# A decoder layer on one core: the first batch's norm and transposition inside the last scan step, and the projection blocks of the latents between those of the last context tile

### What is the reference?

```python
x = _layernorm(x + _L0_attn_ref(x, ...))        # selective scan over the 256 tokens, 16 states per channel
x = _layernorm(x + _L0_xattn_ref(x, ctx, ...))  # 32 query heads, 8 key/value heads, keys of context and x
x = _layernorm(x + _L0_ffn_ref(x, ...))         # 8 experts, top 2
# inside the attention:
kv = jnp.concatenate([context, latents], axis=1)
k = rms_norm((kv @ Wk).reshape(...), k_norm_w)
v = (kv @ Wv).reshape(...)
```

### What does the change do?

It moves work and adds none. On DVE the norm of batch 0 goes behind quarter 28, its low split to right behind quarter 31, and the last context tile's low halves of the keys ahead of those of its values and of the norm of batch 1. On PE the transposition of batch 0 goes ahead of the key blocks of context tile 7, the first latent tile's keys ahead of that tile's last value block, and the second latent tile's keys ahead of the transposition of batch 1. On ACT the high split of batch 0 and the squares of tile 7 go ahead of the last `y_evac`. `KV_AT` gives the number of each block in PE's new order, for ACT's waits.

```diff
+KV_ORDER = [(j, blk) for j in range(CT + TT) for blk in range(4)]
+KV_ORDER.remove((CT - 1, 3))
+KV_ORDER.insert(4 * CT + 1, (CT - 1, 3))
+KV_AT = {jb: n + 1 for n, jb in enumerate(KV_ORDER)}
...
-                act.wait_ge(S["kv_mm"], 4 * j + blk + 1)
+                act.wait_ge(S["kv_mm"], KV_AT[j, blk])
...
+            act.wait_ge(S["xd_ready"], STEPS)
+            xT_high(0, False)
+            ctx_kv(QUARTERS)
             y_evac(STEPS - 1)
-            ctx_kv(QUARTERS)
+            ctx_k_high(QUARTERS + 2)
             ctx_kv(QUARTERS + 1)
-            ctx_k_high(QUARTERS + 2)
-            ctx_kv(QUARTERS + 3)
...
-            xT_high(0, False)
+            squares(0)
+            ctx_kv(QUARTERS + 3)
             kv_high(0)
+            squares(1)
             xT_high(1, False)
-            for t in range(1, TT):
+            kv_high(1)
+            for t in range(2, TT):
+                squares(t)
                 kv_high(t)
...
                 ctx_lows(Q)
+                if Q == 28:
+                    apply_norm(0)
...
+            xT_low(0)
             y_add(STEPS - 1)
             dve.wait_ge(S["r_ev"], NB * HC + 1)
             stats(1)
-            apply_norm(0)
-            apply_norm(1)
-            ctx_v_low(CT - 1, 0)
             k_low(CT - 1, 0, kvb[0])
             k_low(CT - 1, 1, kvb[1])
+            ctx_v_low(CT - 1, 0)
+            apply_norm(1)
             ctx_v_low(CT - 1, 1)
-            xT_low(0)
             kv_low(0)
             xT_low(1)
...
                     if at == 0:
+                        if r == CT - 1:
+                            pe.wait_ge(S["g_ready"], QUARTERS - 1)
+                            xT_transpose(0)
                         ctx_block(r, 0)
...
             ctx_block(CT - 1, 2)
-            ctx_block(CT - 1, 3)
...
             pe.wait_ge(S["g_ready"], QUARTERS)
-            xT_transpose(0)
             pe.wait_ge(S["xT_lo"], 2)
-            kv_products(0)
+            keys(0)
+            ctx_block(CT - 1, 3)
+            vals(0)
+            keys(1)
             pe.wait_ge(S["v_lo"], 2 * CT)
             xT_transpose(1)
-            kv_products(1)
+            vals(1)
             pe.wait_ge(S["xT_lo"], 4)
-            kv_products(2)
+            keys(2)
+            vals(2)
```

More of the change, by code:

```diff
@@ L579, in v_high @@
             def v_high(j, blk, dst, bank):
-                act.wait_ge(S["kv_mm"], 4 * j + 2 + blk + 1)
+                act.wait_ge(S["kv_mm"], KV_AT[j, 2 + blk])
                 act.activation(dst, bank, ACT.Copy).then_inc(S["v_hi"], 1)
@@ L620, in ctx_kv, with xT_high @@
                     ctx_v_high(r, 1)
+            def xT_high(m, wide):
+                for c in range(2):
+                    bank = xtb[m][c].rearrange("p (c t) -> p c t", c=2)
+                    part = (slice(None), slice(2 * c, 2 * c + 2), slice(m % 2 * SX, (m % 2 + 1) * SX))
+                    act.wait_ge(S["xT_tr"], 2 * m + c + 1)
+                    act.activation(xh[0][part], bank, ACT.Copy).then_inc(S["xT_hi"], 1)
+                for c in range(2 * wide):
+                    bank = xtb[m][c].rearrange("p (c t) -> p c t", c=2)
+                    act.wait_ge(S["xT_lo"], 2 * m + c + 1)
+                    act.activation(x2T[:, 2 * c:2 * c + 2, m % 2 * SX:(m % 2 + 1) * SX], bank, ACT.Copy)\
+                        .then_inc(S["xT_f"], 1)
             exps(0, 0)
@@ L639, in _, with squares @@
                 ctx_kv(Q)
+            act.wait_ge(S["xd_ready"], STEPS)
+            xT_high(0, False)
+            ctx_kv(QUARTERS)
             y_evac(STEPS - 1)
-            ctx_kv(QUARTERS)
+            ctx_k_high(QUARTERS + 2)
             ctx_kv(QUARTERS + 1)
-            ctx_k_high(QUARTERS + 2)
-            ctx_kv(QUARTERS + 3)
[L646 to L657, removed]
+            def squares(t):
+                for blk in range(2):
+                    k_square(t + CT, blk, kvp[blk])
             def kv_high(t):
                 j = t + CT
-                for blk in range(2):
-                    k_square(j, blk, kvp[blk])
                 v_high(j, 0, Vx[0][:, t, 0:512], kvp[2])
@@ L1142, in ctx_block, with xT_transpose @@
                          PC_K + 4 * blk if blk < 2 else PC_V + 4 * (blk - 2), kvb[blk])
+            def xT_transpose(m):
+                pe.wait_ge(S["ln_x"], 2 * m + 2)
+                for c in range(HC):
+                    for t in range(2):
+                        last = pe.transpose(xtb[m][c // 2][:, c % 2 * SX + t * P:c % 2 * SX + (t + 1) * P],
+                                            x1[:, m % 2 * 2 + t, c * P:(c + 1) * P], ident[:, :])
+                    if c % 2:
+                        last.then_inc(S["xT_tr"], 1)
             def split_groups(n):
@@ L1186, in _, with keys @@
             ctx_block(CT - 1, 2)
-            ctx_block(CT - 1, 3)
[L1189 to L1201, removed]
+            def keys(t):
                 j = t + CT
@@ L1205, in kv_products, with vals @@
                         pe.wait_ge(S["k_lo"], 2 * j + blk - 1)
-                    kv_block(j, blk, src, PC_K + 4 * blk, kvp[blk])
+                    kv_block(j, blk, lambda a, c: xh[a][:, c, t * P:(t + 1) * P], PC_K + 4 * blk, kvp[blk])
+            def vals(t):
+                j = t + CT
                 if t == 0:
@@ L1211, in kv_products @@
                         pe.wait_ge(S["v_lo"], 2 * j + blk - 1)
-                    kv_block(j, 2 + blk, src, PC_V + 4 * blk, kvp[2 + blk])
+                    kv_block(j, 2 + blk, lambda a, c: xh[a][:, c, t * P:(t + 1) * P], PC_V + 4 * blk, kvp[2 + blk])
             pe.wait_ge(S["g_ready"], QUARTERS)
-            xT_transpose(0)
             pe.wait_ge(S["xT_lo"], 2)
-            kv_products(0)
+            keys(0)
+            ctx_block(CT - 1, 3)
+            vals(0)
+            keys(1)
             pe.wait_ge(S["v_lo"], 2 * CT)
             xT_transpose(1)
-            kv_products(1)
+            vals(1)
             pe.wait_ge(S["xT_lo"], 4)
-            kv_products(2)
+            keys(2)
+            vals(2)
             def q_job(g, h, bank=PG):
@@ L1325, in slot @@
                     values(g, s, first)
-            kv_products(TT - 1)
+            keys(TT - 1)
+            vals(TT - 1)
             q_job(0, 0, q0b[0])
```

### What did one profiled run look like?

The page is one execution under the profiler, slowest core; times in us unless marked ns, Lnnn a source line. Parts: engine busy times, 40 slices in busy tenths (PEclk is TensorE's granted clock), DMA queues, the critical chain, the costliest instruction groups (busy, mean ns, idle before and its releaser), DMA issues.

```text
span 823.6 us, 15406 instructions
## 1 busy us (share of the span) xinstructions
PE 737.0 (89%) x5448; PEld 450.8 (55%) x5448; DVE 604.8 (73%) x997; ACT 473.9 (58%) x1054; POOL 396.5 (48%) x347
## 2 busy tenths in 40 slices
PE   5488788886998899999999799999999998989995
PEld 2144444553445566666666565766666666644442
DVE  4988999973336886777876767876976868447665
ACT  4848776743556675764774655774865766223221
POOL 2899999932412444234333404432540554038771
PEclk7799999999999999999999999999999999999998
DMA  7802651114336798597786966886875978811311
GB/s 237 336 1 51 167 90 27 26 31 123 52 86 176 117 187 166 114 174 138 135 165 121 169 118 122 142 175 114 179 152 96 190 149 134 179 52 52 102 51 51
DMA packets 246457, 101.91 MB, mean 124 GB/s; under 512 B 230048, under 2 KB 230112, under 8 KB 245488
## 3 DMA queue, kind: packets, MB, share of 16 engines
q1 hardware_dynamic: 244432, 100.76, 57.2%
q10 hardware_dynamic: 1952, 0.19, 0.2%
HBM read 43.18 MB, written 1.11 MB: 54 GB/s over the span
## 4 chain that ended last, share of the span: by engine, by line
PE 45%; DVE 28%; issue 11%; ACT 7%; POOL 6%; DMA 2%; ACTq 1%; DVEq 0%; POOLq 0%
PE SR L1396 9%; PE POG L1255 9%; DVE SR L852 7%; PE POG L1294 6%; DVE mx L964 6%; PE POG L1231 5%; PE SR L1270 4%; PE SR L1111 3%; PE SR L1273 2%; PE POG L1111 2%; PE POG L1241 2%; DVE RB L944 2%; DVE RA L944 2%; POOL RB L395 2%; DVE RA L829 2%
## 5 line engine op out<-in xcount | busy, mean ns | idle before, releaser
L704 ACT ACTIVATE RB<-SR,negb,cq 128x768 f32<-128x768 f32 x128 | 126.9, 991 | 135.4 <-DVE negb L971 133.7
L473 POOL TENSOR_TENSOR cq<-ssq,half 128x4 f32<-128x4 f32 x32 | 32.5, 1015 | 271.2 <-DVE ssq L938 271.2
L414 POOL TENSOR_TENSOR RB<-RB 128x512 f16<-128x512 f32 x96 | 128.9, 1343 | 8.0
L964 DVE TENSOR_REDUCE mx<-SR 128x1 f32<-128x768 f32 x128 | 121.5, 949 | 5.6 <-PE SR L1273 5.6
L1270 PE MATMUL SR<-kTc,RA 128*128 (+1 forms) x384 | 105.1, 383 | 5.2 <-issue 4.2
L1294 PE MATMUL POG<-RA,RB 128*128 128x128 f16 x768 | 106.4, 220 | 0.0
L1294 PE MATMUL POG<-RA,Vc_hi 128*128 128x128 f16 x1024 | 93.4, 220 | 3.2 <-DVE RA L949 2.8
L412 POOL TENSOR_SCALAR RB<-RB 128x512 f16<-128x512 f32 x96 | 76.4, 795 | 23.7 <-PE SR L1396 15.6
L1396 PE MATMUL SR<-RB 128*128 128x512 f16 x384 | 85.2, 384 | 2.8 <-DVE RB L879 1.7
L1231 PE MATMUL POG<-RB 128*128 128x512 f16 x360 | 84.1, 384 | 3.0 <-POOL RB L414 2.6
L1294 PEld LDWEIGHTS POG<-RA,Vc_hi 128*128 (+1 forms) x1024 | 73.8, 101 | 19.1 <-issue 3.5
(11 more groups left out here) (148 smaller groups left out, 1285.8 us busy)
## 6 DMA issues: line engine op xcount, KB each, us to landing
RB<-wa SPq DMA_DIRECT2D x48, 256.0 KB, 4.2
RB<-wb SPq DMA_DIRECT2D x48, 256.0 KB, 4.0
RB<-scratch SPq DMA_DIRECT2D x16, 512.0 KB, 5.1
kTc<-pieces SPq DMA_DIRECT2D x4, 1024.0 KB, 8.5
RA<-be SPq DMA_DIRECT2D x1, 2048.0 KB, 7.6
RB<-xT SPq DMA_DIRECT2D x4, 256.0 KB, 3.7
Vc_hi<-pieces SPq DMA_DIRECT2D x1, 1024.0 KB, 18.1
RB<-pieces SPq DMA_DIRECT2D x1, 1024.0 KB, 20.0
```

The lines of the kernel that those rows point to most:

```text
L414: last = pool.tensor_tensor(w[1][:, c, :], f[:, c, :], w[0][:, c, :], ALU.subtract)
L704: act.activation(Pb[s % RING], ring(ph + s)[0], ACT.Exp, scale=cq[:, h, t:t + 1], bias=negb[:, s:s + 1], accum_out=lsum[:, s:s + 1]).then_ ...
L964: dve.reduce_max(mx[:, s:s + 1], ring(ph + s)[0], AX.X).then_inc(S["mx_done"], 1)
```

### How fast was the old version?

| | |
|---|---|
| median of 3 runs | 826.39 us (823.93 to 827.38) |
| the profiled execution | 825.39 us |
| its span, first to last instruction | 823.6 us |
| granted PE clock, mean | 0.967 |
| PE busy | 737.0 us, 89% |
| DVE busy | 604.8 us, 73% |
| ACT busy | 473.9 us, 58% |
| POOL busy | 396.5 us, 48% |

### Faster or slower?

The kernel now needs 1.0% less time.

The changed kernel takes **816.73 us** (median of 6 runs, 816.45 to 818.46) beside 826.05 us (6 runs) for the kernel before: a ratio of 0.9895, interval 0.9881 to 0.9909, or by this ratio 8.7 us less (7.5 to 9.8); the two medians themselves are 9.3 us apart. Forecast were 819.5 us, in a range of 816.2 to 822.8, and a gain of 6.4 us; the rival in which the moved norm is not held up had 7.9 us. The profiled execution's span went from 823.6 to 814.8 us.

What follows compares the result with a forecast made beforehand. PE, the busiest engine, was taken to bound the kernel, with the gain in its gaps: 8.8 - 0.91 - 1.45 = 6.4 us, from 825.9 to 819.5 us, range 816.2 to 822.8.

Steps and rivals of the forecast that it cites:

- rival 1: Norm of batch 0 moved into DVE's scan isn't held up: cost 0.91, gain 7.9, time 818.0 us; chance 0.38.
- the forecast's own gain of 6.4 us: Whole kernel: 8.8 us off PE's path, less 0.91 and 1.45 for the moved norm; chance 0.42.
- PE's path: PE from the last `y_sum` to the first keys of latent tile 2: 36.78 us before, 28.0 after, 8.8 shorter.
- The new wait behind `vals(0)`: PE behind `vals(0)`: the transposition of batch 1 no longer covers the wait, giving back some 0.6 us.
- Nobody late: Four waits on PE's new path: splits, low halves and DMA transposes were all counted as ready in time.
- the worst row: Longest landing time of a DMA transpose in the earlier profile, 6.2 us, against 3.2 usual.
- the spare time: ACT's `khl` overwrite: tile 7's second DMA transpose lands by 193.9, at worst 196.9, and is wanted at 197.3.
- The moved norm: Norm of batch 0 behind quarter 28 on DVE: costs 0.91 us at least, plus 1.45 if held up by POOL.
- the 1.45 us: Behind quarter 28: DVE's norm stands still until POOL's power of 1.65 us ends, losing 1.45 us.
- the other end: Behind quarter 28: POOL's power does not hold the norm up at all, a loss of 0 instead of 1.45.
- The slower rival: Tile 7's DMA transposes stuck behind weight loads, holding ACT and PE; a landing of 17 us gives 830; chance 0.02.
- the one without effect: PE's first wait replaced by an equally long one, `keys(0)` waiting for splits until 190; 825.9 us; chance 0.03.

Runs made afterwards that it cites:

- the kernel without interleaving: Changed kernel with both value blocks of tile 7 run one behind the other, then the first latent keys; 820.78 us, ratio 0.9925 to the kernel before.
- quarter 27 kernel: Changed kernel with the norm of batch 0 behind quarter 27 instead of 28, beside POOL's pair addition of 1024 numbers; 818.85 us, ratio 0.9912.
- the two later profiles: The changed kernel run again twice with nothing changed; 816.21 and 816.88 us.
- the one-line variant: Kernel before with one line moved: DVE writes the low half of tile 7's first value block ahead of the norm of batch 1; 822.14 us, ratio 0.9959.

### Why was the prediction right, and where it was off?

The time lies in the stated range because the range took in rival 1; the forecast's own gain of 6.4 us, with 0.42 behind it, is not what happened.

- **PE's path**: 28.0 us forecast, 27.79 measured; 8.8 gained forecast, 36.78 - 27.79 = 8.99 measured. The new wait behind `vals(0)` was to be 0.6 us and is 0.46; putting the transposition back in front of the keys took it away, which shows its cause. That the wait in front of the second value block and the low clock behind it were the bulk is shown by the kernel without interleaving: 4.5 us. The clock was granted at 1.00 from 175 to 240 us, as forecast.
- **Nobody late**: right. The splits of batch 0 are done by 181.2 and ACT waits for nothing from the DMA. But the DMA was closer than forecast: tile 7's transposes took 6.15 us to issue, not 3.4, and landed 7.4 and 6.9 us after their issues at 189.8 and 191.2, where before they took 3.1 to 3.4 and the worst row was 6.2. So they landed at 197.2 and 198.1. ACT's high halves of latent tile 0 start at 197.53, right behind its own value copy, the second half some 1 us later: about 0.3 and 0.5 us were left of the spare time.
- **The moved norm**: 0.91 us, right, and shown by taking it off DVE (0.92). **The term that failed is the 1.45 us** for being held up by POOL's power; it measured 0. The step was the scaling from instructions of 512 numbers a partition to one of 8 by its length in time. I had named this as the open point, with 0 as the other end, and took the wrong end, though L781 at 78.36 us stood in the trace. The quarter 27 kernel shows the mechanism itself at its full price where POOL moves 1024 numbers. The Trainium skill, "SBUF — State Buffer", section "SBUF: two separate sides", gives the shared pair of ports for the whole instruction to whichever of the two engines' instructions starts first (on DVE it names those with two inputs in SBUF, as L781 has, among others). So with 0.01 us between them the page could not say who would wait, and I had used it for the case that POOL comes first. Nor does the start in the trace settle such a tie: L944 at 268.02 us began 0.03 us ahead of POOL's instruction and was the one to wait. The run at quarter 27 agrees with the page (the norm's first instruction, begun 0.45 us behind the addition, ended only when the addition had ended). The power does not: in the changed kernel's three profiles it began within 0.01 us of the norm, and neither lost anything, and L781, begun 0.18 us into a power, lost nothing either. Here the measurement decides: a power of 1.65 us on few numbers is no such hold. It is not free of every meeting: in the kernel before, where it began 0.31 us before the end of a running norm, the power took 1.82 us instead of 1.65.
- **So rival 1 came about**: 7.9 us forecast for it, 8.09 measured in marks. The time's 8.7 us (7.5 to 9.8) is not told apart from that. In the profiled pair 1.1 us more come from the tail, 604.2 us before and 603.1 after. Tails differ by 0.8 us in one kernel (602.3 to 603.1), and from 600.3 to 604.8 us over the variants but one, so the 1.1 us need no cause of their own. Nor does the clock at the query block decide it: the two later profiles have the low clock at its old place and tails of 602.3 and 602.8 us, shorter still.
- **The slower rival** (DMA transposes stuck behind weight loads) shows in the trace only as the longer issue and landing above, and held nobody; the one without effect does not show at all.
- **What I got wrong beside it**: the one-line variant, by the same fault that I had searched for in the forecast, a queue. DVE's order after the moved instruction mattered as much as the instruction.

### What carries over to other kernels?

When two blocks share a bank, put work of another kind between them, and order the queue of the engine that empties the bank by who waits, not by what is ready: both together gave 8 us here. The norm's place in the scan gave none: it was enough that norm, transposition and splits were done when the first value block ended. An instruction moved into a stage that its engine bounds costs its full length there, unless an idle engine can take it even at four times the time. Before moving a DVE instruction that works in SBUF alone, look which POOL instruction runs at the new place: instructions over 512 or 1024 numbers a partition held such instructions off here, powers over 8 did not.

### What did the runs show that I had not expected?

- A POOL power over 8 numbers a partition, 1.65 us long, and DVE's norm begun within 0.01 us of each other, do not touch each other, in all six profiles where they meet so; a POOL addition of 1024 numbers makes the norm's pair of instructions last 2.65 us instead of 0.99.
- POOL's `tensor_scalar` over 512 numbers takes 2.07 us with two scalars read per partition (half of 4.14), where its instruction with constants over the same length, which writes f16 and not f32, takes 0.62.
- The clock fell to 0.50 behind idle times of PE of 2.52, 3.26, 3.56 and 5.05 us, and behind the same idle 2.61 us the 12 matmuls took 4.21 to 4.44. Each time that cost 1.3 to 2.8 us more than the wait itself. In the changed kernel's first profile it fell at 256 us behind an idle of only 1.28 us; the two later profiles have the same idle there, and the clock stayed at 1.00.
- An unchanged stretch of 600 us differs by 0.8 us between three profiles of one kernel, while 55 us of the scan's end repeat to 0.01 us. Small edits are better judged by such a distance than by the total.
